# Two sets of transfers of a recommender kernel move from SyncE's queue to GpSimd's

**Profiler page.** How to read it: one execution, slowest core, us unless ns; L and a number is a source line. 1 busy time by engine, 2 the same in 40 slices (tenths; PEclk the granted TensorE clock), 3 DMA queues, 4 the chain that set the end, 5 groups by cost and what they waited for, 6 DMA issues and landing times. The chain is left out here.

```text
span 3180.9 us, 34455 instructions
## 1 busy us (share of the span) xinstructions
PE 2949.1 (93%) x13136; PEld 2426.6 (76%) x13136; DVE 1269.1 (40%) x1217; ACT 915.1 (29%) x1175; POOL 896.9 (28%) x609
## 2 busy tenths in 40 slices
PE   8999999999999999999699999999798899995397
PEld 6888877888888888888588888888676677774375
DVE  4323455533323030000333433333354268989525
ACT  2000011100222020000455555555322244444323
POOL 5555555754554545443500000000011200000000
PEclk9999999999999999999899999999899999998698
DMA  5221234422544252221411001110377633232201
GB/s 179 75 74 69 73 114 163 139 73 69 189 159 166 94 175 73 76 74 48 141 53 53 31 27 48 53 53 26 92 266 263 218 90 99 85 98 66 80 21 34
DMA packets 212066, 316.20 MB, mean 99 GB/s; under 512 B 14881, under 2 KB 113185, under 8 KB 209570
## 3 DMA queue, kind: packets, MB, share of 16 engines
q1 hardware_dynamic: 179170, 229.27, 23.1%
q10 hardware_dynamic: 31808, 85.99, 7.0%
q0 software_dynamic: 1024, 0.07, 0.0%
HBM read 208.32 MB, written 106.96 MB: 99 GB/s over the span
## 5 line engine op out<-in xcount | busy, mean ns | idle before, releaser
L217 PE MATMUL ps<-mov_hi,w_hi 128*128 128x512 f32 x2176 | 674.3, 391 | 21.1 <-DVE mov_lo L351 13.7
L217 PE MATMUL ps<-mov_lo,w_hi 128*128 128x512 f32 x2176 | 671.1, 390 | 0.0
L217 PE MATMUL ps<-mov_hi,w_lo 128*128 128x512 f32 x2176 | 671.0, 390 | 0.0
L193 POOL TENSOR_TENSOR w_hi<-w_stage,zeros 128x512 fp32r<-128x512 f32 x272 | 379.8, 1396 | 668.7 <-PE ps L217 505.4
L217 PEld LDWEIGHTS ps<-mov_hi,w_hi 128*128 128x128 f32 x2176 | 408.5, 188 | 110.9 <-issue 13.5
L217 PEld LDWEIGHTS ps<-mov_lo,w_hi 128*128 128x128 f32 x2176 | 409.2, 188 | 85.3
L217 PEld LDWEIGHTS ps<-mov_hi,w_lo 128*128 128x128 f32 x2176 | 409.0, 188 | 85.3
L196 POOL TENSOR_TENSOR w_lo<-w_stage,w_hi 128x512 fp32r<-128x512 f32 x272 | 425.7, 1565 | 21.3
L1197 PE MATMUL ri_banks<-int,a 128*128 128x512 f32 x1536 | 369.8, 403 | 37.8 <-ACT a L1211 37.8
L267 ACT ACTIVATE out_sb<-ps,bias_cols 128x1024 f32<-128x1024 f32 x68 | 76.0, 1117 | 1084.5 <-PE ps L217 1080.9
L1197 PEld LDWEIGHTS ri_banks<-int,a 128*128 128x128 f32 x1536 | 294.4, 193 | 113.2 <-ACT a L1211 24.2
(11 more groups left out here) (205 smaller groups left out, 3980.9 us busy)
## 6 DMA issues: line engine op xcount, KB each, us to landing
w_stage<-in_w_enc SPq DMA_DIRECT2D x272, 256.0 KB, 3.0
u_scratch<-out_sb ACTq DMA_DIRECT2D x68, 512.0 KB, 2.6
a<-attn_scratch SPq DMA_DIRECT2D x64, 512.0 KB, 3.9
load_sb<-u_scratch SPq DMA_DIRECT2D x32, 512.0 KB, 5.2
h_scratch<-load_sb ACTq DMA_DIRECT2D x32, 512.0 KB, 4.9
load_sb<-h_scratch SPq DMA_DIRECT2D x32, 512.0 KB, 4.7
o_scratch<-o_sb SPq DMA_DIRECT2D x64, 256.0 KB, 2.0
o_stage<-o_scratch SPq DMA_DIRECT2D x32, 512.0 KB, 10.3
```

The costliest lines, as they stand in the source:

```text
L193: pool.tensor_tensor(w[0][:, q, :], w_stage[:, q, :], zeros[:], ALU.add) \
L217: last = pe.matmul(ps[:, j, half * HALF:(half + 1) * HALF], w[wp][:, q, kk * P:(kk + 1) * P], mov[mp][:, k, half * HALF:(half + 1) * HALF] ...
```

**Old kernel.**

| what | value |
|---|---|
| time, median of 3 runs | 3182.31 us (3182.02 to 3186.43) |
| the profiled execution | 3182.75 us, span 3180.9 us |
| busy share of the span | TensorE 93%, weight loads 76%, VectorE 40%, ScalarE 29%, GpSimd 28% |
| granted TensorE clock, mean | 0.968 of full speed |
| DMA over the span | 316.20 MB, mean 99 GB/s |
| DMA queues by time of their packets | SyncE's 23.1% of 16 engines' span, ScalarE's 7.0% |
| loads of interference matrices in the projection | 6, issue to landing 5.4 to 11.1 us with the two of the projection's own matrices |
| stores of the superposition | 8, issue to landing 2.8 to 5.2 us |

**Reference program.**

```python
# sr, si: outputs of two encoders, each (1024, 4, 512); w: softmax over the 4 states
out_r = einsum('bhnm,bhmd->bhnd', w, vr) ; out_i = einsum('bhnm,bhmd->bhnd', w, vi)
attn_r = out_r @ Wo_r.T + bo_r                     # the projection
attn_i = out_i @ Wo_i.T + bo_i
R = einsum('bnd,ned->bne', attn_r, int_Wr) - einsum('bnd,ned->bne', attn_i, int_Wi)
I = einsum('bnd,ned->bne', attn_r, int_Wi) + einsum('bnd,ned->bne', attn_i, int_Wr)
phase = arctan2(Ii * Rj - Ri * Ij, Ri * Rj + Ii * Ij)   # for all pairs i, j of the 4 states
f = cos(phase) * strength
sup_r = einsum('bijd,bjd->bd', f, R) ; sup_i = einsum('bijd,bjd->bd', f, I)
...                                                # normalised, measured, top network
```

**Modification.** The loads of the interference matrices in the projection are issued by GpSimd, each ahead of its own subtraction, and count on a semaphore of their own. The stores of the superposition are issued by GpSimd at the end of its interference program, each when its tile is complete. The waits of the loads and stores stay the same; what stood between them on SyncE's queue closes up.

```diff
@@ output_projection_phase
+        int_loaded = sem("int_loaded")
...
-            def load_int(j):
-                if j == 0:
-                    sp.wait_ge(wo_split, 2)
-                else:
-                    sp.wait_ge(int_split, j)
-                sp.dma_start(stage[:], t["int_w"][j // 2, :, j % 2 * MATRIX:(j % 2 + 1) * MATRIX]) \
-                    .then_inc(stage_loaded, 16)
...
             for tile in range(1, ROW_TILES):
                 for c in range(2):
                     load_o(tile, c)
-                if tile - 1 < INT_HALVES:
-                    load_int(tile - 1)
...
             for j in range(INT_HALVES):
+                if j == 0:
+                    pool.wait_ge(wo_split, 2)
+                else:
+                    pool.wait_ge(int_split, j)
+                pool.dma_start(stage[:], t["int_w"][j // 2, :, j % 2 * MATRIX:(j % 2 + 1) * MATRIX]) \
+                    .then_inc(int_loaded, 16)
                 pool.wait_ge(int_rounded, j + 1)
...
-                    act.wait_ge(stage_loaded, 16 * (2 + j + 1))
+                    act.wait_ge(int_loaded, 16 * (j + 1))
@@ interference_phase
             for i in range(A_PLACES + 1, CHUNKS * ROW_TILES):
                 load_a(i)
-                if i % CHUNKS == CHUNKS - 1 and i // CHUNKS >= 2:
-                    tile = i // CHUNKS - 2
-                    sp.wait_ge(sup_done, 2 * (tile + 1))
-                    sp.dma_start(scr["sup"][tile].rearrange("c p e -> p c e"), sup[:]).then_inc(sup_stored, 16)
-            for tile in range(ROW_TILES - 2, ROW_TILES):
-                if tile == ROW_TILES - 1:
-                    for m, name in enumerate(("w_Mr", "w_Mi")):
-                        sp.wait_ge(ri_read, UNITS - 2 + m)
-                        sp.dma_start(m_stage[m], t[name]).then_inc(m_loaded[m], 16)
-                sp.wait_ge(sup_done, 2 * (tile + 1))
-                sp.dma_start(scr["sup"][tile].rearrange("c p e -> p c e"), sup[:]).then_inc(sup_stored, 16)
+            for m, name in enumerate(("w_Mr", "w_Mi")):
+                sp.wait_ge(ri_read, UNITS - 2 + m)
+                sp.dma_start(m_stage[m], t[name]).then_inc(m_loaded[m], 16)
             sp.wait_ge(sup_stored, 16 * ROW_TILES)
...
+            for tile in range(ROW_TILES):
+                pool.wait_ge(sup_done, 2 * (tile + 1))
+                pool.dma_start(scr["sup"][tile].rearrange("c p e -> p c e"), sup[:]).then_inc(sup_stored, 16)
```

**Estimate beforehand.** VectorE was taken to bound the interference phase, late tile loads to hold up the projection. 3182 - 23 (interference waits) - 14 (projection gaps) + 2 (added costs) = 3147 us, range 3132 to 3166.

**Effect.** Run time went down by 1.6%.

| | time, median | ratio to before, 95% interval |
|---|---|---|
| before | 3182.45 us | |
| after | 3132.82 us (3129.55 to 3134.64) | 0.984 (0.9823 to 0.9857) |

The profiled execution of the changed kernel spans 3132.8 us, 48.1 us less than the 3180.9 of before. The prediction had 3147 us. Its direction was right, its size too small: 35 us forecast, about 50 measured.

The account below looks back on a forecast made before the run.

Parts of the forecast that it names:

- VectorE sets the pace: Interference phase: VectorE is the bound, waiting 4.01 us for a store to land before it can reuse the buffer.
- six waits of 26.0 us for the late store: Interference phase: VectorE's six waits for superposition stores issued late behind chunk loads, 26.0 us in all, would go.
- 23 us of it would show: Interference phase: 23 of the 26 us counted as gain, VectorE staying the bound narrowly.
- TensorE comes next: Interference phase: TensorE would bind next, at 44.8 us for a tile's 192 matmuls against VectorE's 46.9 us.
- I count 14: Projection: 14 of 21.8 us in five TensorE gaps counted as gain, with DMA engines already 0.79 busy.
- 2 us for the last store and the emptying of GpSimd's queue: End of the interference phase and two block ends: slower store issue and queue emptying may cost 2 us.
- The feared slow queue: Slower case: six stores from GpSimd's queue take 33 us each to land, time about 3220 us; slower given 0.04.
- the 22.8 us that there were: Interference phase: a store issued at once would have about 22.8 us to land, against about 5.

**Why the change gained 50 us, and the forecast had 35.**

**The main cause.** In the kernel before, SyncE issued all these transfers in program order: a load of an interference matrix that waited for GpSimd's subtraction held up the tile loads behind it, and a store of the superposition whose data were complete stood behind chunk loads. Taking them out of that order shortened the projection by 31.4 us (229.3 to 197.9) and the interference phase by 21.6 us (463.4 to 441.7). That it is the order and not the other engine's queue is shown from both sides. With all transfers left on SyncE's queue but put into a better order, the kernel took 3132.38 us, 0.9841 of before, as much as the change gained. With the 14 transfers on GpSimd's queue but the old waits put back, it took 3178.14 us, 0.9974. The Trainium skill says in DMA: Bandwidth & Descriptors, section Issuing engines are not separate DMA queues, that starting transfers from several engines saves only the time that a sequencer needs to initiate them. The runs agree that the queue as such gives little, but the 14 moved transfers took only 0.33 to 0.60 us each to issue on SyncE, some 6.5 us in all; what counted were the waits that stand in the same program order.

**The interference phase: right.** The forecast said that VectorE sets the pace, that six waits of 26.0 us for the late store vanish, and that 23 us of it would show, since TensorE comes next. The waits vanished, and 21.6 us showed. With the stores alone moved the phase fell by 23.0 us. Of what is missing to 26.0, VectorE spends 2.7 us more waiting for ScalarE (its waits for the reciprocal's square rose from 6.9 to 9.6 us), and the first superposition comes 0.9 us later in the phase. TensorE did not become the bound: VectorE's halves follow each other every 23.5 us.

**The projection: mechanism right, size wrong.** The forecast said that TensorE's gaps come from late tile loads, which the runs bear out; of the 21.8 us in gaps it said "I count 14", because the DMA engines were already busy at 0.79. This term is the step that failed: the projection gained 31.4 us where 14 were counted, for two reasons. First, the gaps closed almost wholly: from start to start they had taken 22.6 us more than a matmul each, and 1.7 us is left, so 20.9 us were gained, not 14. The DMA engines went to 0.92 at 306 GB/s, and the result's stores landed later (ScalarE waited 91.2 us for them instead of 69.5), but that wait lay beside TensorE's work and did not stop it. Second, a term was missing: the clock. Before the change 59 of 768 matmuls ran slow, 0.42 us apart instead of 0.227, most of them at the lower clock of 1.2 GHz; after it 9. The sum of their excess fell from 11.6 to 1.8 us, another 9.8 us. With 0.5 us from an earlier first matmul this makes 31.2 of the 31.4 us. The row that told of it was in the forecast: a granted clock of 0.94 in that stretch beside 1.00 in the other. It was read for its DMA share alone. The Trainium skill, in TensorE: Matmul & The Clock Gate, Part 1: The HAM clock gate, has the low rate as the default that activity releases. The trace agrees: in the kernel before, the granted clock was 0.50 in the 3 us in which TensorE stood idle in the first gap, and 0.91 in a stretch behind it in which TensorE worked throughout.

That idle time is what costs the clock was tested by filling the gaps of the kernel before with throw-away matmuls: the granted clock stayed at 1.00 through the first gap, 17 matmuls were slow instead of 59, and the projection took 224.3 us instead of 229.3. It also shows a limit: of 8.6 us that the matmuls gained there only 5.0 came out, because TensorE then waited 4.0 us longer for the tiles, whose loads still came late. In the change gaps and slow matmuls went together, since the loads came early.

**What was added: nothing where it was looked for.** The forecast had 2 us for the last store and the emptying of GpSimd's queue, for which no row of before stood. From the last write of the superposition to the first transfer of the top phase it was 7.55 us before and 7.55 us after. The feared slow queue did not come either: a store landed in 3.2 us (median), against the 22.8 us that there were.

**What stays open.** The top phase, whose instructions are the same, took 205.1 us in the profile before and 211.7, 208.5 and 207.2 us in three profiles of the changed kernel. It took 211.7 us also in the kernel before with throw-away matmuls in the projection's gaps, where every transfer is issued as before; so the moved transfers are not needed for it. Two things go with the lengths. One is the clock: the top phase of the kernel before and of the first profile of the changed kernel (stretch, length, busy time of TensorE, its weight loads, VectorE and the others, granted clock, DMA share, GB/s):

```profile
2975.85:3180.90 205.05, 167.75 (x704) 131.39 (x704) 76.03 (x92) 62.63 (x89) 12.30 (x5) 0.90 0.13 44
2921.14:3132.80 211.66, 171.42 (x704) 133.92 (x704) 78.48 (x92) 62.63 (x89) 11.86 (x5) 0.88 0.13 43
```

The same 704 matmuls took 3.7 us longer at the lower mean clock. The other is one VectorE addition, which took 2.8 to 2.9 us instead of 0.69 in 5 of the 13 profiles, the first of the changed kernel among them. In the ten profiles without fillers in this phase, the phase was 37.3 to 37.9 us longer than TensorE's busy time where the addition was normal (six profiles) and 40.0 to 40.4 us longer where it was slow (four). What decides either in one execution wasn't settled. Without these 6.6 us the first profile would have shown 55 us.

**What to carry to other kernels.**

A transfer that has to wait belongs behind everything on its queue that is ready sooner, or on another queue; look in the timeline of the queue for a transfer that starts long after its data were complete, and for loads that follow it in a burst. Both cures are worth the same here, and reordering costs no other engine. When a change closes gaps of TensorE, price each gap with the matmuls behind it that ran at the lower clock as well: a granted clock below 1.00 in the stretch tells that there is something to win beyond the idle time.

**What the runs showed of the hardware that was not expected.**

The landing time of the same 512 KB store went with its moment and not with the queue: from GpSimd it took 3.2 us (median; single ones up to 5.4 in the three profiles of the changed kernel) when it was issued as soon as the tile was complete, and 5.1 us when it was held until a chunk's place came free; from SyncE 5.0 and 5.1 us (medians) right among chunk loads, but 3.4 and 2.8 us for the last two stores of the kernel before, which stand behind the last chunk load.

A gap of 3.9 to 5.9 us from start to start in TensorE's work cost some 9 matmuls of 0.42 us each behind it, about 1.9 us a gap, some 40% of the mean gap of 4.5 us on top of it. Not every gap did: with the old waits put back, two gaps of 2.63 and 2.96 us were each followed by a single slow matmul.

The DMA engines' busy share of 0.79 at 265 GB/s left room for 306 GB/s at 0.92 with tile loads landing sooner than before (7.2 us against 10.3), once they no longer started together with a 1 MB matrix load (with the waits put back, so that they did, it was 10.1 us).
